# A graph-attention edge loop: three of its row-end duties handed from one engine or queue to another, with a wider gather window

## The edit

1. `WINDOW` is 224 and not 192, so `LANES` is 112 and not 96: a window load moves 112 KB and not 96 KB.
2. Window loads of rows 3 to 99 are issued by SyncE, ahead of the stores of its turn, and not by ScalarE at the end of its turn.
3. The stores of the sums are issued by SyncE for chains 0 and 1 and by ScalarE (at the end of its turn) for chains 2 and 3; SyncE had issued all four.
4. The two copies of the carried sum are made by ScalarE (`carry`, between `compacted(i - 1)` and `gains(i)`), and no longer by VectorE in `values`; a semaphore `kept_ok` tells VectorE.

```diff
-WINDOW = 192
+WINDOW = 224
 LANES = WINDOW // 2
...
@@ SyncE, save_sums
-                for c, at in enumerate(addresses(sp, edge_at[i:i + 1, :])):
+                for c, at in zip(range(0, 2), addresses(sp, edge_at[i:i + 1, 0:2])):
                     if i:
                         sp.wait_ge(ew_out[c], 16 * i)
                     sp.dma_start(w_d[0][bass.ds(at, TE), :], quad(3, i % 3, WIDE)[1:SLOTS, c, :]).then_inc(ew_out[c], 16)
...
             for i in range(ROWS + 2):
+                if i + 3 < ROWS:
+                    load_windows(sp, i + 3)
                 if i % BLOCK == 0 and BLOCK <= i < ROWS - BLOCK:
                     load_block(i // BLOCK + 1)
                 if i >= 2:
                     save_sums(i - 2)
...
@@ ScalarE
+            def carry(i):
+                act.wait_ge(mx_ps, i + 1)
+                act.wait_ge(ec_cp, i)
+                kept = quad(3, (i - 1) % 3, WIDE)[0:1, :, :]
+                act.activation(gathered(i)[0:1, :, :], kept[:, :, 0:D], ACT.Copy)
+                act.activation(factors[0:1, i, :, 0:H], kept[:, :, D:D + H], ACT.Copy).then_inc(kept_ok, 1)
...
+            def save_sums(i):
+                act.wait_ge(ec_cp, i + 1)
+                if i == 0:
+                    act.wait_ge(zero_out, 16)
+                for c, at in zip(range(2, 4), addresses(act, edge_at[i:i + 1, 2:4])):
+                    if i:
+                        act.wait_ge(ew_out[c], 16 * i)
+                    act.dma_start(w_d[0][bass.ds(at, TE), :], quad(3, i % 3, WIDE)[1:SLOTS, c, :]).then_inc(ew_out[c], 16)
...
             edges_mixed(0)
-            load_windows(act, 3)
             for i in range(ROWS + 1):
                 if i + 1 < ROWS:
                     edges_mixed(i + 1)
                 if i:
                     compacted(i - 1)
+                if 0 < i < ROWS:
+                    carry(i)
                 if i < ROWS:
                     gains(i)
-                if i + 4 < ROWS:
-                    load_windows(act, i + 4)
+                if i:
+                    save_sums(i - 1)
...
@@ VectorE, values
+                dve.wait_ge(ex_ok, i + 1)
                 if i:
-                    dve.wait_ge(mx_ps, i + 1)
-                    dve.wait_ge(ec_cp, i)
-                    kept = quad(3, (i - 1) % 3, WIDE)[0:1, :, :]
-                    st.did(dve.tensor_copy(gathered(i)[0:1, :, :], kept[:, :, 0:D]))
-                    st.did(dve.tensor_copy(factors[0:1, i, :, 0:H], kept[:, :, D:D + H]))
-                    st.wait()
+                    dve.wait_ge(kept_ok, i)
                 if i >= 3:
                     dve.wait_ge(ec_ps, i - 2)
-                dve.wait_ge(ex_ok, i + 1)
                 dve.tensor_tensor(by_head(row[:, :, 0:D]), by_head(gathered(i)), per_head(ex), ALU.mult)
```

More of the change, by code:

```diff
@@ L318, in gnn_kernel @@
             sem("row_ok"), sem("row_ps"), sem("pos_ok"), sem("slot_ok"), sem("slot_ps"), sem("slot_cp"))
-        typ_in, hot_ok, coef_ps, coef_cp = sem("typ_in"), sem("hot_ok"), sem("coef_ps"), sem("coef_cp")
+        typ_in, hot_ok, coef_ps, coef_cp, kept_ok = (
+            sem("typ_in"), sem("hot_ok"), sem("coef_ps"), sem("coef_cp"), sem("kept_ok"))
         rowt_out, dlast_out, dlast_in, tile_ok, tile_in = (
```

## What the kernel has to compute

```python
xl = (x @ Wl).reshape(n, H, C)
xr = (x @ Wr).reshape(n, H, C)
m = xl[src] + xr[dst]
e = jax.nn.leaky_relu(m, NEG_SLOPE)
logits = jnp.einsum('ehc,hc->eh', e, att)
amax = jax.ops.segment_max(logits, dst, num_segments=n)
ex = jnp.exp(logits - amax[dst])
denom = jax.ops.segment_sum(ex, dst, num_segments=n)
alpha = ex / (denom[dst] + 1e-16)
out = jax.ops.segment_sum(alpha[:, :, None] * xl[src], dst, num_segments=n)
```

## Where the time went without the edit

| | |
|---|---|
| median of 3 runs | 3222.43 us (3217.4 to 3228.63) |
| the profiled execution | 3217.4 us, span 3215.5 us |
| busy share of the span | TensorE 89%, VectorE 79%, ScalarE 51%, GpSimd 53% |
| node projections, before the edge loop | about 60 to 380 us of the span |
| edge loop, steady part | 400 to 840 us; its last store lands at 884.5 us |

### Profiler output for the unedited kernel

How to read it: one execution, slowest core, us unless ns; L and a number is a source line. 1 busy time by engine, 2 the same in 40 slices (tenths; PEclk the granted TensorE clock), 3 DMA queues, 4 the chain that set the end, 5 groups by cost and what they waited for, 6 DMA issues and landing times.

```text
span 3215.5 us, 64715 instructions
## 1 busy us (share of the span) xinstructions
PE 2852.2 (89%) x16743; PEld 2059.8 (64%) x16743; DVE 2553.5 (79%) x7856; ACT 1654.8 (51%) x3920; POOL 1690.3 (53%) x2037
## 2 busy tenths in 40 slices
PE   4898799999858888999799999699989999968897
PEld 4888688888735555888455555488845555536665
DVE  5999899999958897888677777544457777759998
ACT  2555223222224444999566666444446666645665
POOL 1110577777502222777777777322267777735554
PEclk9999899999979998999899999899999999989999
DMA  6999688888658886998333333399933333339997
GB/s 170 263 278 274 160 186 184 186 182 184 155 150 237 244 243 202 293 293 273 97 104 104 104 103 104 91 298 304 298 105 104 104 103 104 104 84 328 331 341 259
DMA packets 744191, 621.24 MB, mean 193 GB/s; under 512 B 75517, under 2 KB 624622, under 8 KB 743822
## 3 DMA queue, kind: packets, MB, share of 16 engines
q1 hardware_dynamic: 546308, 361.80, 39.2%
q0 software_dynamic: 54208, 130.20, 15.0%
q10 hardware_dynamic: 143306, 125.07, 13.5%
HBM read 382.65 MB, written 234.13 MB: 192 GB/s over the span
## 4 chain that ended last, share of the span: by engine, by line
POOL 25%; DMA 21%; DVE 17%; issue 13%; PE 12%; ACT 8%; ACTq 2%; SPq 2%; DVEq 0%; POOLq 0%
POOL work L912 24%; DMA w_d<-work 15%; ACT work L1399 4%; PE bank L1202 3%; PE bank L1209 3%; DMA work<-w_d 3%; ACT work L1391 2%; DVE work L1784 2%; DVE work L1713 1%; DVE work L1715 1%; DVE self_logit L1717 1%; PE bank L1222 1%; DVE work L1929 1%; PE bank L1176 1%; DVE work L1930 1%
## 5 line engine op out<-in xcount | busy, mean ns | idle before, releaser
L2043 DVE SCALAR_TENSOR_TENSOR work<-bank,coef,work 128x128 f32<-128x128 f32 x2400 | 674.9, 344 | 242.3 <-ACT work L1433 239.0
L1155 PE MATMUL bank<-basis_s,work 128*128 128x512 f32 x1600 | 756.6, 596 | 1.8 <-ACT work L1426 1.8
L870 POOL DMA_INDIRECT work<-xl_d,slot_src x400 | 384.3, 961 | 204.1 <-issue 202.3
L912 POOL DMA_INDIRECT work<-x_d,slot_src x400 | 383.7, 959 | 126.3 <-issue 121.6
L912 POOL DMA_INDIRECT work<-h_d,slot_src x400 | 383.0, 957 | 123.8 <-issue 121.6
L1433 ACT ACTIVATE work<-bank,coef 128x128 f32<-128x128 f32 x800 | 294.0, 367 | 227.1 <-PE bank L1155 227.1
L1155 PEld LDWEIGHTS bank<-basis_s,work 128*128 128x128 f32 x1600 | 274.8, 192 | 197.2 <-issue 192.9
L1166 PEld LDWEIGHTS bank<-work 128*126 128x126 f32 x1600 | 207.6, 189 | 101.6 <-issue 100.9
L1209 PEld LDWEIGHTS bank<-work 128*128 128x128 f32 x1552 | 205.2, 193 | 97.1 <-issue 92.4
L884 POOL DMA_DIRECT2D conv_d<-work x99 | 73.8, 750 | 322.1 <-DVE work L1932 313.5
L1202 PE MATMUL bank<-work,loop_s 128*128 128x512 f32 x392 | 211.3, 621 | 33.9 <-ACT work L1473 33.1
(11 more groups left out here) (274 smaller groups left out, 6632.2 us busy)
## 6 DMA issues: line engine op xcount, KB each, us to landing
w_d<-work SPq DMA_DIRECT2D x800, 62.5 KB
work<-in_x_dram SPq DMA_DIRECT2D x194, 256.0 KB, 4.4
work<-x_d SPq DMA_DIRECT2D x194, 256.0 KB, 4.5
work<-xr_d ACTq DMA_DIRECT2D x388, 96.0 KB
w_d<-work SPq DMA_DIRECT2D x400, 66.9 KB
work<-w_d SPq DMA_DIRECT2D x398, 64.0 KB, 3.4
work<-w_d ACTq DMA_DIRECT2D x390, 64.0 KB, 3.4
xl_d<-work SPq DMA_DIRECT2D x97, 256.0 KB, 3.0
```

Source lines behind the costliest of these rows:

```text
L870: pool.indirect_dma_start(gathered(i)[:, c, :], None, xl_d, bass.IndirectOffsetOnAxis(ap=slot_src[:, a:a + 1], axis=0)).then_inc(e_in[i % ...
L912: pool.indirect_dma_start(quad(0, i % 3)[:, c, :], None, (x1_d, h1_d)[l], bass.IndirectOffsetOnAxis(ap=slot_src[:, a:a + 1], axis=0)).then ...
L1155: pe.matmul(psum[YBANKS[k % 5]][:, :], quad(1, i % 2)[:, c, :], basis_s[:, l, :, :].rearrange("k b n -> k (b n)"), start=True, stop=True). ...
L2043: ins = dve.scalar_tensor_tensor(o, psum[YBANKS[k % 5]][:, b * D:(b + 1) * D], coef[:, i, l, c, b:b + 1], o, ALU.mult, ALU.add)
```

## On the chip

New time over old: 1.0119, so slower.

The changed kernel takes 3261.39 us (3253.65 to 3261.93, median of 4 runs) against 3219.91 us for the kernel before beside it: a ratio of 1.0119, interval 1.0092 to 1.0148. It is slower by about 1.2%, some 38 us. The ratio is over all fast runs of both kernels, and so it is not exactly the quotient of the two medians. The profiled execution took 3247.68 us, span 3245.8 us.

The account below looks back on a forecast made before the run. The prediction took TensorE, VectorE, GpSimd's gathers and the store chain to bound the edge loop; 10 to 15 us from faster rows, 1 us from fewer queued stores, less 2 us for windows, gave -11 us: 3211 us, between 3197 and 3240.

Parts of the forecast that it names:

- stores formed a chain as long as a row: Edge loop: the stores form a fourth chain, each taking about as long as a row, 5.13 us, and 3.08 us at the end.
- the wider windows, through a higher DMA share, may take back 2 us: Edge loop: wider windows raise the DMA share from 0.82 to about 0.88, making every transfer later; may cost 2 us.
- the 0.6 us a row that VectorE gives up is worth 10 to 15 us: Edge loop: VectorE, freed of copies and waiting, falls to about 4.4 us a row; rows of 4.95 to 5.0 us expected.
- A lead of six rows: Edge loop: GpSimd needs 5.03 us a row but runs some six rows ahead, so part of that lead can be used.
- ScalarE has room for the copies, as it is busy for 129 of 440 us: Edge loop: ScalarE can take over VectorE's copies of the carried sum, being busy only 129 of 440 us.
- The strongest way to the other side: Edge loop: stores queued behind windows take 5.4 us, SyncE paces rows, loop grows some 27 us to 3249; slower: 0.22.

## Looking back

### Why the prediction was wrong

**The time.** A gain of 11 us was forecast, with a range of 3197 to 3240 us; the change cost about 38 us (3261.39 us against 3219.91, a ratio of 1.0119). The place was right (the whole difference is in the edge loop), and so was the reading that stores formed a chain as long as a row. The sum missed what lengthens that chain.

**The main cause.** Each store of 125 rows runs on five of the 16 DMA engines: the changed kernel's trace has 794 end marks (packets of 4 bytes) for 159 stores, 5.0 each, and the trace of the kernel before 16.0 for each window load. They are the same five for all stores: in the changed kernel's steady part the stores of both queues together have more than seven packets in flight for 0.3% of the time, with stores of 112 rows for 15%. In the kernel before, every row sends 4 x 25 store packets of 32 ns, 4 x 6 window packets of 71 ns and four gather packets of 334 ns to each of these five; the sum is 3.2 + 1.7 + 1.3 = 6.2 us of overlapping packets in a row of 5.1 us, while the other eleven engines have 3.0 us (an estimate from the packet records, with windows and gathers even over 16). By this estimate the five were full before the change, behind a mean share of 0.82, and fewer than five packets are in flight there for 0.2% of the time. The change sends each of them four window packets more a row and puts the stores of two chains in the queue of the windows. A store of one chain waits for the one before, so its landing time is the time of a row: 5.1 us became 5.5. With the stores cut to 112 rows, which spreads them over 16 engines, the changed kernel took 0.9978 of the kernel before instead of 1.0119, though 115 rows, on five engines and with only 3% more bytes than 112, gave 1.0047. The kernel before with stores of 112 rows took 0.9945, so 0.33% of the cost stays when no store runs on five engines, of 1.19%.

By the Trainium skill (DMA: Bandwidth & Descriptors, "Why a DMA increments its semaphore by 16 and not by 1") a transfer runs on the largest number of engines up to 16 that divides its slowest dimension on both sides, and, where SyncE or ScalarE issues it, only the engines in use mark its end: that is 5 for 125 rows and for 115, and 16 for 96 and 112. The counts of end marks agree: 5.0, 5.0, 16.0 and 15.9.

**Step that failed: the wider windows, through a higher DMA share, may take back 2 us.** It was worked out from the mean DMA share, 0.82 to 0.88. With nothing moved but the carry, 224 rows for 192 took the kernel from 1.0011 to 1.0058 of the kernel before, 15 us; with the window loads and half of the stores in their new queues 20 us. What they held up is the chain of stores on the five engines. This is the term that was mis-sized most. The mean over 16 engines says nothing of the five that the stores use.

**Step that failed: the 0.6 us a row that VectorE gives up is worth 10 to 15 us.** With nothing changed but the two copies made by ScalarE, the kernel took 1.0011 of the kernel before. VectorE's busy time did fall by 34 us of 440, but GpSimd's gathers then filled the stretch to the last microsecond (334.6 us of work, 105.5 us of issue, no wait for the ring). A lead of six rows was taken as slack; it can be used up once, but here the kernel before was already within 1.8 us of GpSimd's rate. The copies also went into the chain from the copied sums to the exponentials, at 633 ns on ScalarE for 413 ns on VectorE, and VectorE waits there 42.2 us with the carry alone and 68.1 us in the changed kernel.

**Step that failed: ScalarE has room for the copies, as it is busy for 129 of 440 us.** Busy time is not its turn. ScalarE issues in order, so a store that waits for the store before it stops its copies too: 222.6 us of waiting in the changed kernel. With the windows on SyncE these waits were still the better choice: with all stores on SyncE and ScalarE free of such waits the changed kernel was slower (1.0207 against 1.0119), but with the windows in front of the stores in ScalarE's queue the waits grew to 292.6 us and the kernel took 1.0340. No run shows what the waits cost by themselves.

**The strongest way to the other side** was named: stores behind 448 KB of windows in SyncE's queue, SyncE pacing all rows through the next window loads, 3249 us, with a chance of 0.22 for slower. It happened in part: a store in the chain takes 5.35 us in the median, near the 5.4 us of that case, and a row 5.5 us, TensorE waits for window loads that were issued a turn late, and when SyncE's stores were put one turn later most of those waits went and the kernel took 1.0090 of the kernel before instead of 1.0119. The places were about half of the loss: the places of the transfers cost 14 us with windows of 192 rows and 20 us with 224. The other half is the width, which needs no new place to cost.

**The account**, by ratios: the carry 0.1% (its interval reaches nothing), the width 0.5%, the places 0.4%, and 0.2% more for width and places together; in sum 1.2%.

### What to carry to other kernels

Where transfers wait for each other in a chain, find out on how many DMA engines one of them runs, from its row count and its end marks, before reading the mean DMA share: in this kernel five nearly full engines stood behind a share of 0.82, and dropping 13 unused rows of 125 made the kernel before 0.55% faster. A queue that loads ahead and also stores in a chain makes each wait for the other. Time taken from an engine is worth only the distance to the next engine that fills the stretch; add up work and fixed issue of each, and a ring's lead doesn't count as distance.

### What was unexpected of the hardware

- The row count of a store decides how many DMA engines it uses: 5.0 end marks a store with 125 and with 115 rows, 15.9 with 112. The step from 125 to 115 rows, with 8% fewer bytes, gave 0.7% of the kernel's time, that from 115 to 112, with 3% fewer, another 0.7%.
- Indirect gathers of 128 rows cost GpSimd 0.95 to 1.00 us each in every kernel here, and 0.30 us of issue between them; 346 to 350 of them fill 440 us.
- A copy of 1 x 512 floats took 413 ns on VectorE and 633 ns on ScalarE.
- With windows on SyncE, two stores a row on a second queue saved 0.9% (1.0119 against 1.0207).
